# Attention: ScalarE does the other work of a step ahead of the exponential of the pair two steps on

**Profile.** The page is one execution under the profiler, slowest core; times in us unless marked ns, Lnnn a source line. Parts: engine busy times, 40 slices in busy tenths (PEclk is TensorE's granted clock), DMA queues, the critical chain, the costliest instruction groups (busy, mean ns, idle before and its releaser), DMA issues. The chain is left out here.

```text
span 633.1 us, 11702 instructions; the slowest of 8 cores (627.2 to 633.1 us)
## 1 busy us (share of the span) xinstructions
PE 568.2 (90%) x4732; PEld 399.2 (63%) x4732; DVE 382.8 (60%) x708; ACT 328.8 (52%) x560; POOL 225.6 (36%) x221
## 2 busy tenths in 40 slices
PE   5999999977997898888889989798899998788997
PEld 3677777735675676666656654365468864555774
DVE  2655455667676766667258874699956633534464
ACT  3377677845476657666445616400023524655755
POOL 1445678643114320330014534122363101652653
PEclk9999999989699999799999999899999999999999
DMA  8900000002112211220000004100000000200000
GB/s 229 305 24 2 1 1 0 1 11 49 26 33 46 51 22 39 42 34 2 1 2 1 2 2 150 52 0 1 0 2 4 2 3 4 84 2 0 1 1 17
DMA packets 23172, 19.77 MB, mean 31 GB/s; under 512 B 18448, under 2 KB 20240, under 8 KB 22224
## 3 DMA queue, kind: packets, MB, share of 16 engines
q1 hardware_dynamic: 23120, 19.04, 11.7%
HBM read 15.11 MB, written 0.26 MB: 24 GB/s over the span
## 5 line engine op out<-in xcount | busy, mean ns | idle before, releaser
L1024 ACT ACTIVATE s_E<-s_E 128x1024 f32<-128x1024 f32 x36 | 38.2, 1060 | 70.0 <-DVE s_E L1096 70.0
L717 POOL CAST s_Qbd<-s_Q 32x512 fp32r<-32x512 f32 x56 | 34.0, 607 | 99.5 <-ACT s_Q L679 96.6
L1094 DVE TENSOR_REDUCE s_top<-s_s_ps 128x16 f32<-128x1024 f32 x36 | 44.0, 1223 | 30.3 <-PE s_s_ps L885 23.4
L915 PEld LDWEIGHTS s_o_ps<-s_Vbd,s_PT 128*64 128x64 f32 x1152 | 38.1, 142 | 22.1 <-ACT s_PT L1056 14.2
L885 PE MATMUL s_s_ps<-s_Kbd,s_Qbd 64*128 64x256 f32 x432 | 37.3, 306 | 12.0 <-DVE s_E L1096 6.4
L915 PE MATMUL s_o_ps<-s_Vbd,s_PT 128*64 128x18 f32 x1152 | 41.7, 216 | 5.9 <-ACT s_PT L1056 5.9
L1096 DVE TENSOR_TENSOR s_E<-s_s_ps,s_top 128x1024 f32<-128x1024 f32 x36 | 44.1, 1224 | 1.2
L1056 ACT COPY s_PT<-s_t_ps 128x512 f32<-128x512 f32 x72 | 38.4, 585 | 8.9 <-PE s_t_ps L901 8.6
L1338 POOL TENSOR_TENSOR s_h<-s_u,s_a 128x512 f32<-128x512 f32 x16 | 20.2, 1282 | 63.2 <-ACT s_u L1307 63.2
L885 PEld LDWEIGHTS s_s_ps<-s_Kbd,s_Qbd 64*128 64x128 f32 x432 | 29.8, 195 | 20.3 <-issue 14.5
L901 PE MATMUL s_t_ps<-ident,s_E 128*128 128x128 f32 x288 | 41.7, 291 | 0.0
(11 more groups left out here) (486 smaller groups left out, 1465.1 us busy)
## 6 DMA issues: line engine op xcount, KB each, us to landing
s_Kbd<-s_K SPq DMA_DIRECT2D x112, 32.0 KB
s_C<-in_ctxT SPq DMA_DIRECT2D x9, 256.0 KB, 3.0
others<-in_xT SPq DMA_DIRECT2D x1, 1792.0 KB, 12.5
s_raw_experts<-in_s_gate SPq DMA_DIRECT2D x1, 1280.0 KB, 8.6
s_raw_experts<-in_s_up SPq DMA_DIRECT2D x1, 1280.0 KB, 11.2
s_raw_experts<-in_s_down SPq DMA_DIRECT2D x1, 1280.0 KB, 5.8
s_w_down<-in_s_down SPq DMA_DIRECT2D x1, 1024.0 KB, 9.7
s_raw_experts<-in_s_gate SPq DMA_DIRECT2D x1, 1024.0 KB, 11.9
```

The source lines that it names most:

```text
L717: pool.tensor_copy(Qbd[rows, part, :, i % 2], Q[rows, part].bitcast(F32)).then_inc(placed, 1)
L915: mm = pe.matmul(o_ps[b * S:(b + 1) * S, hp * 2 * DV:(hp + 1) * 2 * DV], PT[:, tile * 4 + b * 2 + c, a * S:(a + 1) * S], Vbd[:, u, 2 * pr ...
L1024: act.activation(E[:, pr % 2], E[:, pr % 2], ACT.Exp, scale=DH ** -0.5).then_inc(exp_ready, 1)
L1094: dve.tensor_reduce(top[:, e], s, AX_X, ALU.max).then_inc(top_ready, 1)
```

**Starting point.**

| what | value |
|---|---|
| time, median of 3 runs | 634.95 us (632.03 to 635.8) |
| the profiled execution's own time | 634.91 us |
| its span, slowest core (core 5) | 633.1 us |
| busy: TensorE, VectorE, ScalarE, GpSimd | 568.2, 382.8, 328.8, 225.6 us |
| exponentials (L1024), 36 of them | 38.2 us busy, 1060 ns each, 70.0 us idle before, all for VectorE (L1096) |
| copies of turned exponentials (L1056), 72 | 38.4 us busy, 585 ns each, 8.9 us idle before |
| first attention: exponentials start from | 142.8 us |
| TensorE busy, 180 to 200 us / 240 to 260 us | 17.90 / 17.95 us |
| granted TensorE clock, 180 to 200 / 260 to 280 us | 1.00 / 0.83 |

**Task.**

```python
def _L0_xattn_ref(v, k, q, wq, bq, wk, bk, wv, bv, wo, bo):   # NUM_HEADS = 16, DEPTH = 8
    qh = _split_heads(q @ wq + bq, B)
    kh = _split_heads(k @ wk + bk, B)
    logits = jnp.einsum('bhqd,bhkd->bhqk', qh, kh) / jnp.sqrt(jnp.float32(DEPTH))
    weights = jax.nn.softmax(logits, axis=-1)
    attn = jnp.einsum('bhqk,bhkd->bhqd', weights, vh)
    concat = attn.transpose(0, 2, 1, 3).reshape(B, S, D_MODEL)
    return concat @ wo + bo
x = _layernorm(x + _L0_xattn_ref(ctx_1024, ctx_1024, x, ...), axis=-1)
```

**Modification.** In ScalarE's step the call that does the work beside the pair moves ahead of the exponential of the pair two steps on; the same instructions are issued in another order. GpSimd also waits once, ahead of the second chunk's queries, for its own fill of a router tile.

```diff
--- before.py
+++ after.py
@@ -855,6 +855,8 @@
             for n in range(1, chunk_count):
                 if n == 1:
                     pool.wait_ge(q_zeroed, 2)
+                    if router:
+                        pool.wait_ge(router.zeroed, 1)
                 if n == 4 and router:
                     pool.wait_ge(norm.x_ready, norm.count(0))
                     router.split_x(pool, g)
@@ -1054,11 +1056,11 @@
                         if half == 0 and (inside(n, -1) or pr):
                             act.wait_ge(o_ready, pair)
                         act.copy(PT[:, half * 4:half * 4 + 4], t_ps[:, half].rearrange("p (c q) -> p c q", q=P)).then_inc(pt_copied, 1)
+                    beside(pr, n, u)
                     if pr < PAIRS - 2:
                         exponentials(pr + 2, n)
                     elif inside(n, 1):
                         exponentials(pr + 2 - PAIRS, n + 1)
-                    beside(pr, n, u)
                     split_high(6 + pr, 7 + pr)
```

**Outcome.** The kernel now needs 1.3% more time.

The changed kernel took 642.38 us (median of 4 runs) against 634.19 us for the kernel before, measured beside it: a ratio of 1.0127, 95% interval 1.0092 to 1.0162. It is slower, where 627.0 us was predicted.

A forecast was written before the change was run, and what follows sets the result against it. TensorE, nearly always busy, and the key transfers were taken to bound the first attention; 4 us (middle), 2.5 (first) and 2 (last chunk) made 8.5, taken as 8 off 634.95: 627.0 us, between 622.5 and 632.5.

The forecast's parts named there:

- ScalarE's idle time ahead of the exponential can take its other work, and TensorE's waits shrink: First attention: ready work fills ScalarE's 61.9 us idle ahead of exponentials; three TensorE waits shrink, 14 us together at most.
- The first chunk shortens by about 2.5 us: First attention, first chunk: queries copied some 2.5 us earlier, where TensorE waits 1.7 us for GpSimd; gain about 2.5 us.
- The key transfers bound the middle chunks: First attention: 16 transfers spread the keys of the chunk two ahead; where scores follow their landing, only 0.2 us can be won.
- Middle chunks gain 4 us, because those slowed by the lower clock have slack, and a denser TensorE loses half a microsecond: First attention: 4 us from middle chunks, 1 to 1.5 us each from those clock-slowed; denser TensorE may lose a little clock.
- A slower kernel would come from the value copies ahead of a ready exponential: First attention: copies over 2 us delay that exponential, 1 us in each of seven chunks, 642 us; slower by over 1%: 0.03.
- The last chunk gains 2 us: First attention, last chunk: it has no key transfers to limit the gain, so 2 us was counted.

**Why the prediction was wrong.**

**The main cause.** The change removed TensorE's small waits for ScalarE in the first attention, so TensorE reached each chunk's scores early and stood there for the spread keys, in one pause of 1.7 to 3.1 us. In 43 of 48 such pauses, or within 1 us of their end, the granted clock fell from 1.00 to 0.50. In the middle chunks it stayed there for 3 to 7 us, over the very matmuls that lead to the next key transfers. The way from the scores to the next transfer grew from 6.0 us to 7.6 to 9.0 us, and the chunk from 19.8 to mostly 21.2 to 23.6 us. The main cost is the clock and not the pause: the five middle chunks in which the clock held, pause and all, took 19.7 to 20.1 us. Proof: with 8 useless matmuls in the pause, the changed kernel took 623.3 us and not 642.4, 1.7% under the kernel before, though TensorE had more to do.

Point by point:

- *ScalarE's idle time ahead of the exponential can take its other work, and TensorE's waits shrink.* Right. The value projection's wait for the norm went from 7.1 us to nothing, the weighted sum's from 4.6 to 0.2 us.
- *The first chunk shortens by about 2.5 us.* Right in kind, too small: the distance of the first two key spreads fell from 23.8 to 19.5 us. On two cores with the same clock in this stretch (core 2 before, core 7 after) 2.7 us came ahead of the scores of the second chunk, where the wait for the placed queries (1.7 us) went. Another 1.3 us came behind them: the copy of the projected keys no longer stands behind an exponential, so the next transfers start 4.7 and not 6.0 us after these scores. The prediction did not count that. In the profiled execution before, the clock fell to 0.50 within 2 us of that wait's end on 5 of 8 cores, and there the next chunk took 21.9 to 22.1 us against 19.7 to 19.8 on the other three. So one pause of 1.7 us had been followed by the lower clock already in the trace before the prediction, and it was not read as a warning.
- *The key transfers bound the middle chunks.* Right. In the changed kernel the scores began 13.5 to 14.7 us after the first transfer in every chunk, and with half of the transfers left out a chunk of the new order took 17.6 us. In the old order with half the transfers it stayed at 19.8 us, as ScalarE set the pace there.
- *Middle chunks gain 4 us, because those slowed by the lower clock have slack, and a denser TensorE loses half a microsecond.* This step failed. It asked how busy TensorE would be and not how its idle time would be cut up. In the old order the waits came to about 2.1 us in 20 (17.9 us busy), spread over the chunk, and the clock fell in 4 of 40 middle chunks. The change gathered about as much idle time into one pause per chunk, and it fell in 35 of 40. Five middle chunks went from 102.1 to 109.1 us, a loss of 7 us where a gain of 4 was put down. Density is not the reason: in the new order with half the transfers TensorE was busy 19.93 of 20 us and the clock held 1.00. With the pause filled the five chunks took 99.5 us, 2.5 us less than before, so with the clock held the gain is there, though less than 4 us in the median.
- *A slower kernel would come from the value copies ahead of a ready exponential.* Wrong. With only these copies moved the kernel took 634.0 us, 0.9988 of before.
- *The last chunk gains 2 us.* Only 0.5 us came (43.4 to 42.9 us for the last stretch), as its beginning fell to the lower clock too, for 10 to 14 us on seven of 8 cores: on the slowest from 288 to 302 us. With the pause filled the same stretch took 38.8 us.

**The other 3 us.** From the first attention's last copies to the end the median went from 319.4 to 322.6 us. This too is the clock. Of it 1.7 us is a fall at the end of the second attention (from 563 to 571 us, by core) on 7 of 8 cores. The other 1.5 us lie between the two attentions: that part took 249.3 us on the two cores before on which the clock held, about 251.0 us on the five with a fall between 402 and 411 us, 251.9 us on the one with two falls at other places, and 252.5 us on all cores after. Seven of those had a second fall, between 460 and 472 us, and the eighth a first one of twice the length. The changed work in the second attention does not bring the fall there: a kernel that moved only the first attention's value copies shows it on 5 of 8 cores, and the changed kernel with the filled pause on 1 of 8. What sets these later falls off was not settled.

The Trainium skill's page "TensorE: Matmul & The Clock Gate" (section "HAM oscillation — how this bites in real kernels") describes a kernel whose matmuls wait for a transfer in every tile and start each next tile at the lower clock. The traces here agree: the clock fell in 35 of 40 middle chunks, with 1.65 us for scores that take 0.98 us. The page draws its waits at 3 to 5 us; here pauses of 1.7 to 3.1 us did it. Its advice is to arrange the loop so that TensorE does not wait between tiles; filling the wait reaches the same end here, and gave 19 us.

**What to carry to other kernels.**

Small waits of TensorE that precede one fixed arrival, here key transfers after which the scores can begin 13.5 to 14.7 us from the first, cannot be saved; removing them only moves the idle time to the arrival, where it is in one piece. Before taking such waits away, put the arrival beside the full-speed length of the rest: 19.7 us for the keys against 17.6 for TensorE meant a pause of 2 us per chunk. Then shorten the arrival (24 us gained between the two orders with half the transfers) or fill the pause with matmuls of no use (19 us); those matmuls cost 1.8 us a chunk where there is no pause.

**What the hardware showed that was not expected.**

- One pause in a chunk was enough for the granted clock to fall from 1.00 to 0.50, with TensorE busy up to it: in 5 of 10 pauses of 1.7 to 1.9 us and in all 38 of 1.9 us or more. Pauses at the same place of 1.6 us at most, in the kernel before, had no fall in 9 of 9. Smaller waits with work between them did not rule it out: the clock fell in 4 of 40 middle chunks of the kernel before and in 8 of 40 of the old order with half the transfers.
- The lower clock lasted 3 to 7 us in the middle chunks, and 10 to 14 us in the last one on seven of 8 cores, though TensorE was busy again: on core 3 it was busy all through 288 to 302 us, at 0.50 nearly to the end.
- TensorE at 19.93 of 20 us busy kept 1.00 (new order with half the transfers, core 2), and the clock of none of the 8 cores fell in its middle chunks. In a later stage of that run two cores showed a clock of 0.81 for 4 us (from 366 us), and six cores with the pause filled for 4 to 13 us; what sets it off was not looked into.
- The clock falls at other times on every core: in the profiled execution after, the cores' spans lie 8.9 us apart (631.9 to 640.8), with the pause filled 2.7 us (616.4 to 619.1). As the slowest core sets the time, a clock that falls at random costs more than its mean.
